# A two-layer vision tower: tap chain and loads reordered, ternary weights and layer norms on other engines

**Profile.** One profiled execution on the slowest core, in us unless ns is written; L12 is line 12 of the kernel. 1 busy time (PEld: TensorE's weight loads), 2 busy tenths in 40 slices (PEclk: granted clock), 3 DMA queues, 4 the chain that ended last, 5 costly groups with the idle time before them and its releaser, 6 DMA issues. The chain is left out here.

```text
span 382.1 us, 7705 instructions
## 1 busy us (share of the span) xinstructions
PE 324.3 (85%) x2832; PEld 253.3 (66%) x2832; DVE 298.9 (78%) x815; ACT 188.0 (49%) x327; POOL 127.5 (33%) x174
## 2 busy tenths in 40 slices
PE   1986999829798999999998987769979899988746
PEld 1875788717575778787775854547855677777425
DVE  0353299999999936856788998997995897987893
ACT  1110340100564868577845552534873778765432
POOL 4121001572835626550616301114603533324000
PEclk9997899976999999999999999999988999989978
DMA  8597205000000000000000000000000000000001
GB/s 307 209 377 311 82 1 166 0 0 1 2 1 2 3 0 3 0 4 0 2 3 29 0 2 28 2 1 29 2 3 0 2 1 30 3 2 29 27 1 57
DMA packets 4885, 16.43 MB, mean 43 GB/s; under 512 B 448, under 2 KB 2672, under 8 KB 4464
## 3 DMA queue, kind: packets, MB, share of 16 engines
q1 hardware_dynamic: 4336, 15.14, 10.4%
q10 hardware_dynamic: 512, 0.80, 0.6%
HBM read 13.84 MB, written 2.10 MB: 42 GB/s over the span
## 5 line engine op out<-in xcount | busy, mean ns | idle before, releaser
L888 DVE SCALAR_TENSOR_TENSOR o<-v,taps,o 128x64 f32<-128x64 f32 (+14 forms) x240 | 85.1, 426 | 0.0
L608 PE MATMUL banks<-wp_sb,xT 128*128 128x256 f32 x192 | 51.9, 432 | 12.2 <-DMA xT<-in_x 12.2
L608 PEld LDWEIGHTS banks<-wp_sb,xT 128*128 128x128 f32 x192 | 41.3, 220 | 19.4 <-issue 12.8
L374 POOL TENSOR_SCALAR ve<-mv 128x2 f32<-128x2 f32 x32 | 8.4, 262 | 134.1 <-DVE mv L791 133.8
L401 POOL TENSOR_SCALAR q_blocks<-qT,by_part_sb 128x512 f32<-128x512 f32 x32 | 24.4, 778 | 39.3 <-ACT qT L492 39.3
L799 DVE TENSOR_SCALAR z<-h,mv,rstd 128x256 f32<-128x256 f32 x64 | 28.4, 488 | 8.0 <-POOL rstd L377 7.8
L568 PE MATMUL banks<-zT,attn_sb 128*128 128x256 f32 x128 | 30.9, 387 | 0.8 <-issue 0.8
L423 ACT ACTIVATE zT<-banks 128x512 f32<-128x512 f32 x24 | 14.0, 594 | 34.7 <-PE banks L618 33.1
L568 PE MATMUL banks<-zT,mixer_sb 128*128 128x256 f32 x128 | 30.1, 383 | 0.8 <-issue 0.8
L410 POOL TENSOR_SCALAR att_blocks<-att,by_part_sb 128x512 f32<-128x512 f32 x32 | 23.1, 741 | 15.7 <-issue 10.0
L540 ACT ACTIVATE gated<-banks,qs 128x512 f32<-128x512 f32 x32 | 21.8, 684 | 12.3 <-PE banks L744 12.2
(11 more groups left out here) (147 smaller groups left out, 689.1 us busy)
## 6 DMA issues: line engine op xcount, KB each, us to landing
xT<-in_x SPq DMA_DIRECT2D x8, 768.0 KB, 5.7
q_blocks<-in_w_gate_up SPq DMA_DIRECT2D x1, 2048.0 KB, 8.9
out<-h SPq DMA_DIRECT2D x8, 256.0 KB, 2.1
att_blocks<-in_w_down SPq DMA_DIRECT2D x1, 1024.0 KB, 10.9
attn_sb<-in_attn SPq DMA_DIRECT2D x1, 1024.0 KB, 12.9
wp_sb<-in_w_patch SPq DMA_DIRECT2D x1, 768.0 KB, 4.6
mixer_sb<-in_mixer SPq DMA_DIRECT2D x1, 768.0 KB, 10.7
v_sb<-in_v SPq DMA_DIRECT2D x1, 512.0 KB, 12.0
```

Of the source, the lines that this page charges most:

```text
L608: ins = pe.matmul(banks.at("patch", c)[:, t * HID:(t + 1) * HID], xT[c % XT_BUFS][:, k, tok(t)], wp_sb[:, k, :], start=(k == 0), stop=(k = ...
L888: link(vec.scalar_tensor_tensor(dst[:, :, lag:], src[:, :, 0:SEQ - lag], tap, dst[:, :, lag:], ALU.mult, ALU.add))
```

**Starting point.**

| | before |
|---|---|
| median of 3 runs | 379.17 us (378.07 to 381.15) |
| profiled execution, its span | 383.94 us, 382.1 us |
| mean granted TensorE clock | 0.951 |
| TensorE busy | 324.3 us (85%) |
| VectorE busy | 298.9 us (78%) |
| ScalarE busy | 188.0 us (49%) |
| GpSimd busy | 127.5 us (33%) |
| z = (h - mean) * rstd on VectorE | x64, 28.4 us |
| convolution on VectorE (line 888) | x240, 85.1 us |

**Reference program.**

```python
h = patches @ W.T + b + pos_emb
h = h + attn0(layernorm(h))   # u, v = split(silu(z @ W_uv)); o = causal convolution of v along the
                              # 16 tokens with taps t; (u * o) @ W_o
h = h + ffn0(layernorm(h))    # gelu(z @ U1 @ V1 + b1) @ U2 @ V2 + b2
h = h + attn1(layernorm(h))   # 16 heads; r = relu(centred scores / mean abs)^4, row-normalised
h = h + ffn1(layernorm(h))    # rows and weights quantised: ternary w_gate, w_up, w_down
# taps of the convolution, the same for all images (position n, 16 of them):
t = silu(n * w_in); three times: t = silu((layernorm(t) * g + b) @ w_hid)
taps = (t @ w_out) * gamma ** n
# ternary weight: s = mean(abs(w)); clip(round(w / s), -1, 1) * s
```

**Change tried.** It gives all five lists a new order. The first patch weights and images are loaded in three parts each, two more input buffers are laid over `gated`, and the other loads are spread over the list of SyncE, the mixer weights behind the gate and up weights. The chain of the taps waits for its own small loads only and stands further ahead. The ternary weights are made by ScalarE (scale and round, and the last step) and VectorE (clip) in place of GpSimd. The four layer norms are applied by ScalarE as `h * rstd + shift`, with `shift = -mean * rstd` from two more GpSimd operations each. TensorE starts with seven multiplications of ones, and a bank read by `hida`/`hidb` is given free by their own semaphore, without ScalarE waiting for itself.

```diff
-H_BUFS, XT_BUFS = 5, 2
+H_BUFS, XT_BUFS = 5, 4
 PE_TEXT = """
-    patch.0:0 patch.1:1 patchb.0 tturn0.0:2 patchb.1 tmm0.0 patch.2:3 turn0.0:4 tturn1.0 turn0.1:5 patchb.2
-    tmm1.0 v.0:6 patch.3:7 turn0.2:0 tturn2.0 patchb.3 tmm2.0 u.0:1 tturn3.0 v.1:4 tmm3.0 turn0.3:5 u.1:3
...
+    patch.0:0 tturn0.0:1 patchb.0 tmm0.0 patch.1:2 patch.2:3 turn0.0:4 tturn1.0 patchb.1 tmm1.0 patchb.2 v.0:5
+    u.0:6 turn0.1:7 tturn2.0 patch.3:0 tmm2.0 turn0.2:4 v.1:2 tturn3.0 u.1:3 tmm3.0 v.2:5 wsum.0:6 u.2:7
...
 SP_TEXT = """
-    xload.0 xload.1 xload.2 xload.3 xload.4 xload.5 xload.6 xload.7 store.0 store.1 store.2 store.3 store.4
-    store.5 store.6 store.7
+    xload.0 lposb.0 lrest.0 xload.1 xload.2 lattn.0 lv1.0 lraw.0 lmix.0 xload.3 xload.4 xload.5 xload.6 ldown.0
+    llow.0 xload.7 store.0 store.1 store.2 store.3 store.4 store.5 store.6 store.7
...
+                if op == "xload" and c == 0:
+                    for i in range(3):
+                        sp.dma_start(wp_sb[:, 2 * i:2 * i + 2, :], w_patch[:, 2 * i:2 * i + 2, :]).then_inc(first_landed[i], 16)
+                        sp.dma_start(xT[0][:, 2 * i:2 * i + 2, :], x[0, :, 2 * i:2 * i + 2, :]).then_inc(first_landed[i], 16)
...
 # GpSimd, rs
                     pool.tensor_scalar(ve[g][:, :], mv[g][:, :, 1], EPS, None, ALU.add).then_inc(var_eps, 1)
                     var_count += 1
+                    pool.tensor_scalar(shift[g][:, :], mv[g][:, :, 0], -1.0, None, ALU.mult).then_inc(shift_ready[n], 1)
                     pool.wait_ge(var_eps, var_count)
                     pool.tensor_tensor(rstd[g][:, :], ve[g][:, :], half_pow[:, :], ALU.pow).then_inc(rstd_ready[n], 1)
+                    pool.wait_ge(rstd_ready[n], c + 1)
+                    pool.wait_ge(shift_ready[n], 2 * c + 1)
+                    pool.tensor_tensor(shift[g][:, :], shift[g][:, :], rstd[g][:, :], ALU.mult).then_inc(shift_ready[n], 1)
...
-                elif op.startswith("tern"):
-                    pool.tensor_scalar(w, w, winv[:, n:n + 1], ROUND, ALU.mult, ALU.add).then_inc(tern_step, 1)
-                    pool.wait_ge(tern_step, 2 * n + 1)
-                    pool.tensor_scalar(w, w, ROUND + 1.0, ROUND - 1.0, ALU.min, ALU.max).then_inc(tern_step, 1)
-                    pool.wait_ge(tern_step, 2 * n + 2)
-                    pool.tensor_scalar(tern[TERNARY[n]], w, -ROUND, 1.0, ALU.add, ALU.mult).then_inc(tern_done, 1)
...
 # ScalarE
+                elif op.startswith("ta"):
+                    act.activation(w, w, ACT.Copy, bias=ROUND, scale=winv[:, n:n + 1]).then_inc(tern_scaled, 1)
+                elif op.startswith("tern"):
+                    act.wait_ge(tern_clipped, n + 1)
+                    act.activation(tern[TERNARY[n]], raw[TERNARY[n]], ACT.Copy, bias=-ROUND).then_inc(tern_done, 1)
+                elif op in ("z0", "z1", "z2", "z3"):
+                    n, g = int(op[-1]), c % H_BUFS
+                    if c >= Z_BUFS[n]:
+                        act.wait_ge(*banks.full(f"turn{n}", c - Z_BUFS[n]))
+                    act.wait_ge(shift_ready[n], 2 * c + 2)
+                    for t in range(TT):
+                        ins = act.activation(z[n][c % Z_BUFS[n]][:, t, :], h[g][:, t, :], ACT.Identity,
+                                             bias=shift[g][:, t:t + 1], scale=rstd[g][:, t:t + 1])
+                    ins.then_inc(z_ready[n], 1)
...
-                    act.wait_ge(hid_ready, FF * c + 4 * (group + 1))
-                    act.sem_inc(banks.out_of(src, c, 0), 1)
-                    act.sem_inc(banks.out_of(src, c, 1), 1)
...
 # TensorE
+            pe.wait_ge(cleared, 1)
+            for _ in range(7):
+                pe.matmul(banks.at("patch", 0)[:, 0:P], ones[:, :], ones[:, :], start=True, stop=True)
...
 # VectorE
-                return [vec.tensor_scalar(slot[:, t, :], h[g][:, t, :], mv[g][:, t, 0:1], rstd[g][:, t:t + 1],
-                                          ALU.subtract, ALU.mult) for t in range(TT)]
...
+                elif op.startswith("tb"):
+                    vec.wait_ge(tern_scaled, n + 1)
+                    vec.tensor_scalar(w, w, ROUND + 1.0, ROUND - 1.0, ALU.min, ALU.max).then_inc(tern_clipped, 1)
```

More of the change, by code:

```diff
@@ L57 @@
[L57 to L71, removed]
@@ L72 @@
-    t4b.6:7 t4a.7:5 t4b.7:6 db.6 da.7:0 db.7
+    patch.0:0 tturn0.0:1 patchb.0 tmm0.0 patch.1:2 patch.2:3 turn0.0:4 tturn1.0 patchb.1 tmm1.0 patchb.2 v.0:5
+    u.0:6 turn0.1:7 tturn2.0 patch.3:0 tmm2.0 turn0.2:4 v.1:2 tturn3.0 u.1:3 tmm3.0 v.2:5 wsum.0:6 u.2:7
+    patch.4:4 patch.5:2 patch.6:1 patchb.3 patchb.4 patchb.5 wo.0:3 wo.1:5 patch.7:7 turn0.3:6 patchb.6
+    turn1.0:0 turn0.4:4 v.3:3 turn1.1:6 u1.0:5 v.4:0 u1.1:4 u.3:3 ffa.0:56 u.4:4 patchb.7 ffb.0:56 wo.2:3 u2.0:4
+    u2b.0 ffa.1:56 v2.0:0 ffb.1:34 u2.1:5 turn1.2:6 u2b.1 u1.2:3 v2.1:4 turn2.0:0 ffa.2:56 k.0:3 q.0:0 ffb.2:45
@@ new lines @@
+    turn2.1:6 u2.2:3 wo.3:0 k.1:6 scores.0:4 q.1:5 turn1.3:0 wo.4:6 sumsa.0:4 u2b.2 sumsb.0 scores.1:5 v2.2:6
+    turn1.4:0 spread.0:3 sumsa.1:4 vv.0:5 sumsb.1 vv.1:6 u1.3:3 turn2.2:5 av.0:4 k.2:6 u1.4:0 q.2:3 proj.0:5
+    ffa.3:34 spread.1:6 vv.2:0 ffb.3:56 scores.2:3 u2.3:4 av.1:0 u2b.3 turn3.0:5 proj.1:6 v2.3:3 g0.0:04
+    sumsa.2:5 sumsb.2 g1.0:63 g2.0:05 turn2.3:6 g3.0:43 spread.2:0 k.3:6 turn3.1:4 q.3:3 vv.3:0 av.2:5 t4a.0:3
+    g0.1:40 t4b.0:3 da.0:4 g1.1:06 db.0 g2.1:35 scores.3:0 g3.1:64 proj.2:3 ffa.4:56 sumsa.3:2 turn0.5:0 sumsb.3
@@ new lines @@
+    ffb.4:45 v.5:6 u.5:0 t4a.1:3 spread.3:4 t4b.1:5 u2.4:2 turn3.2:6 da.1:0 u2b.4 av.3:4 db.1 v2.4:3 g0.2:52
+    proj.3:6 g1.2:45 g2.2:30 turn2.4:4 wo.5:3 k.4:1 turn0.6:4 g3.2:05 q.4:2 turn1.5:3 v.6:1 u.6:4 u1.5:6 vv.4:0
+    ffa.5:23 t4a.2:5 scores.4:6 t4b.2:4 turn3.3:1 ffb.5:23 da.2:0 u2.5:5 db.2 sumsa.4:4 u2b.5 sumsb.4 v2.5:1
+    g0.3:62 g1.3:35 g2.3:07 wo.6:6 turn0.7:3 g3.3:01 v.7:7 turn2.5:3 spread.4:4 u.7:0 k.5:6 turn1.6:7 q.5:1
+    vv.5:3 u1.6:0 av.4:4 ffa.6:12 wo.7:7 ffb.6:56 proj.4:3 u2.6:0 u2b.6 scores.5:4 turn1.7:1 v2.6:2 t4a.3:7
@@ new lines @@
+    u1.7:5 t4b.3:6 sumsa.5:0 ffa.7:34 sumsb.5 ffb.7:12 da.3:5 turn3.4:7 db.3 turn2.6:6 spread.5:3 u2.7:4 k.6:0
+    u2b.7 q.6:1 v2.7:2 g0.4:75 av.5:6 vv.6:3 scores.6:0 turn2.7:4 proj.5:1 k.7:2 sumsa.6:7 q.7:3 sumsb.6 vv.7:6
+    turn3.5:5 g1.4:40 g2.4:12 scores.7:3 g3.4:75 sumsa.7:6 spread.6:4 g0.5:10 sumsb.7 g1.5:23 g2.5:75 av.6:4
+    g3.5:21 spread.7:7 proj.6:6 t4a.4:5 t4b.4:4 av.7:0 da.4:2 db.4 proj.7:7 turn3.6:1 g0.6:35 g1.6:64 g2.6:02
+    t4a.5:1 g3.6:73 t4b.5:5 da.5:6 turn3.7:4 db.5 g0.7:17 g1.7:53 g2.7:04 g3.7:21 t4a.6:5 da.6:0 t4b.6:3 t4a.7:2
@@ L73 @@
+    t4b.7:4 db.6 da.7:6 db.7
 """
 ACT_TEXT = """
[L75 to L78, removed]
@@ L84 @@
-    zt2.7 sqa.6 s3.4 sqb.6 xqt.5 ke.7 qe.7 s0.5 qa.7 s1.5 gqa.4 s2.5 sabs.7 s3.5 gqb.4 sqa.7 sqb.7 aa.6 yt.6
-    aa.7 gqa.5 gqb.5 yt.7 xqt.6 s0.6 s1.6 s2.6 s3.6 xqt.7 s0.7 s1.7 s2.7 s3.7 gqa.6 gqb.6 gqa.7 gqb.7
+    tsilu.0 tdecay.0 tact0.0 z0.0 zt0.0 wabs0.0 tact1.0 wabs1.0 z0.1 vs.0 z0.2 us.0 zt0.1 tact2.0 zt0.2 vs.1
+    wabs2.0 us.1 vs.2 us.2 ta0.0 ta1.0 z0.3 ta2.0 z1.0 zt0.3 z0.4 zt1.0 zt0.4 z1.1 vs.3 zt1.1 tern0.0 low.0
+    low.1 tern1.0 hida.0 us.3 us.4 vs.4 hidb.0 tern2.0 low2.0 hida.1 z1.2 hidb.1 zt1.2 low2.1 z2.0 low.2 zt2.0
@@ new lines @@
+    hida.2 ke.0 z2.1 qe.0 qa.0 zt2.1 hidb.2 ke.1 z1.3 sabs.0 sqa.0 qe.1 sqb.0 qa.1 zt1.3 low2.2 z1.4 sabs.1
+    sqa.1 sqb.1 aa.0 z2.2 zt1.4 low.3 zt2.2 yt.0 ke.2 low.4 qe.2 qa.2 hida.3 aa.1 z3.0 sabs.2 hidb.3 yt.1 sqa.2
+    low2.3 sqb.2 xqt.0 s0.0 z3.1 s1.0 z2.3 s2.0 zt2.3 s3.0 aa.2 qe.3 xqt.1 qa.3 gqa.0 s0.1 ke.3 gqb.0 yt.2 s1.1
+    s2.1 sabs.3 s3.1 sqa.3 sqb.3 z0.5 hida.4 zt0.5 hidb.4 z3.2 vs.5 us.5 gqa.1 aa.3 gqb.1 low2.4 xqt.2 yt.3 s0.2
+    z2.4 s1.2 s2.2 zt2.4 z0.6 ke.4 zt0.6 s3.2 z1.5 qe.4 zt1.5 qa.4 z3.3 low.5 us.6 vs.6 hida.5 gqa.2 sabs.4
@@ new lines @@
+    gqb.2 xqt.3 hidb.5 sqa.4 sqb.4 low2.5 s0.3 s1.3 s2.3 z0.7 zt0.7 z2.5 s3.3 vs.7 zt2.5 z1.6 us.7 aa.4 zt1.6
+    qe.5 ke.5 qa.5 low.6 yt.4 hida.6 hidb.6 z1.7 low2.6 sabs.5 zt1.7 z3.4 sqa.5 low.7 sqb.5 gqa.3 gqb.3 hida.7
+    z2.6 hidb.7 xqt.4 zt2.6 aa.5 ke.6 low2.7 qe.6 qa.6 s0.4 z2.7 yt.5 sabs.6 zt2.7 sqa.6 sqb.6 ke.7 z3.5 qe.7
+    qa.7 xqt.5 s1.4 s2.4 sabs.7 s3.4 sqa.7 sqb.7 aa.6 s1.5 s0.5 s2.5 yt.6 s3.5 aa.7 gqa.4 gqb.4 z3.6 yt.7 xqt.6
+    s0.6 s1.6 z3.7 gqa.5 s3.6 gqb.5 s2.6 xqt.7 s0.7 s1.7 s2.7 s3.7 gqa.6 gqb.6 gqa.7 gqb.7
@@ L98 @@
[L98 to L102, removed]
+    tap0.0 tstat0.0 tnorm0.0 sgn.0 tgamma.0 tcopy0.0 embed.0 tstat1.0 tnorm1.0 tcopy1.0 embed.1 tstat2.0 embed.2
@@ new lines @@
+    tnorm2.0 tcopy2.0 tcopy3.0 ttaps.0 conva.0 conva.1 convb.0 convb.1 convc.0 convc.1 convd.0 convd.1 gateo.0
+    gateo.1 wmean.0 embed.3 embed.4 addwo.0 conva.2 addwo.1 convb.2 tb0.0 convc.2 tb1.0 convd.2 conva.3 gateo.2
+    convb.3 tb2.0 convc.3 addwo.2 conva.4 addv2.0 convb.4 convd.3 addv2.1 gateo.3 convc.4 kpar.0 convd.4 gateo.4
+    addwo.3 kpar.1 mask.0 addwo.4 den.0 mask.1 addv2.2 smul.0 vpar.0 den.1 vpar.1 kpar.2 addproj.0 smul.1 vpar.2
```

(153 more changed lines are left out.)

31 lines of the change are left out of this document (4 added, 27 removed).

**After the run.** The kernel now needs 5.9% less time.

The change takes the kernel from 380.16 us (median of four runs; 379.17 was that of the first three) to 356.60 us, a ratio of 0.941 with a 95% interval of 0.9325 to 0.9495. The profiled execution of after took 356.55 us, its span is 354.8 us, 27.3 us less than before. That of before, with 383.94 us, was 3.8 us slower than its median, so differences between the two traces add up to 27.3 us and not to the 23.6 us of the medians.

A forecast was written before the change was run, and what follows sets the result against it. TensorE was taken to bound 120 to 160 us, VectorE 80 to 100 and 200 to 240, late taps the start; gains of 12 (taps), 1 (first load), 6 and 7 us make 26 of 379.2: 353 us, range 341 to 367.

The forecast's parts named there:

- Taps and first loads: Before the first convolution: tap chain put ahead saves 12 us, first operands loaded in thirds save 1 us.
- The first projection: At the kernel's start: the first patch projection starts some 2 us sooner, partly the same gain as the taps'.
- The convolution stage: In 70 to 120 us: about 6 us gained from norms gone and a faster clock, less the clips.
- norms gone: VectorE gets rid of the layer norm applications, 25.5 us of its time after 75 us alone.
- a faster clock: In 70 to 120 us: TensorE's granted clock, 0.74 from 80 to 100 us, rises; part of the 6 us there.
- three clips: VectorE takes on three clips of the ternary weights, about 5 us, set against the gain in 70 to 120 us.
- GpSimd's trade: GpSimd sheds the ternary passes and gains two small operations a norm: about even.
- The later stage: In 200 to 280 us, where VectorE sets the pace at first: about 7 us gained, until TensorE limits there too.
- The other side: Each norm reaches its transpose 1 us later on 32 occasions, eating the gain: 384 us; chance of slower 0.04.
- ScalarE's 64 applications: ScalarE pays for 64 norm activations of some 0.47 us, about 30 us, and has room, above all early.

**Why the prediction was right, and where its sum was not.**

The main cause of the measured 23.6 us (380.16 to 356.60) is that the part of the kernel up to the end of the first five convolutions, which VectorE limits, got shorter, by 28 us in the two profiled executions: it starts 12.9 us sooner, because the taps are ready at 35.9 instead of 48.8 us, and its stage takes 67.4 instead of 82.8 us, above all because nine GpSimd passes over 2048 elements a partition no longer hold a VectorE step each. Nothing is gained net behind it: those 250 us are 1.0 us longer. The spans of the two profiled executions differ by 27.3 us and not by 23.6, since that of before was 3.8 us slower than its median.

- Taps and first loads were forecast at 13 us in all; in the traces they give 12.9 us. With the first convolution alone held back by 14.1 us, the changed kernel took 370.8 us and its span grew by 14.2 us, so an earlier start passes through to the end, as the prediction had it. The size was right with some luck: in the slow execution of before TensorE ran from 35 to 40 us at a granted clock of 0.50 (1.2 of 2.4 GHz), after it had been busy for 1.95 of the 5 us ahead of that, and in two other runs with the old head the taps came 2.0 and 2.3 us earlier. Against those the gain is 10.6 to 10.9 us. Which part of the new head gave how much wasn't tried.
- The first projection was forecast some 2 us sooner; it starts 3.3 us sooner, and as forecast that is part of the same gain.
- The convolution stage was forecast at 6 us, from norms gone and a faster clock less three clips; it gave 15.4 us. This is the step that failed. The sum put GpSimd's trade, ternary passes shed and two small operations a norm gained, at "about even", as if GpSimd's time were a cost to GpSimd alone. But in the trace of before a convolution step of 208 elements took 2.06 us beside a pass and 0.42 us without, and over the nine passes VectorE lost 14.9 us. With nothing but the ternary weights moved, the kernel before took 369.9 us instead of 379.2, its stage 72.6 us instead of 82.8, and it took no more (369.6 us) when GpSimd's list was filled up with small powers for as long: it is the held VectorE steps and not GpSimd's queue. The Trainium skill says the same in "SBUF — State Buffer", section "Who interferes with whom": a VectorE instruction with two inputs in SBUF contends with a GpSimd instruction that reads SBUF, and the loser waits for the whole of the other's instruction. The trace agrees for these long passes, at 1.7 us a step, and not for the powers of 128x2, beside which no convolution step took longer.
- The norms were rightly counted in this stage: their 6.3 us of VectorE's time left it, and with them back on VectorE the changed kernel's stage took 71.1 instead of 67.4 us. VectorE's clips were put at 5 us and took 3.6 (three of 1.21 us). The faster clock gave next to nothing: the granted clock of the stage rose from 0.94 to 1.00, as TensorE's idle time in it went from 13.7 to 2.1 us, but with the first convolution held back it was 0.90 and the stage took only 1.0 us more.
- The later stage, 200 to 280 us, was forecast at 7 us; net it gave nothing. The norms do count behind the convolution stage: put back on VectorE, the changed kernel took 365.0 us, 8.4 us more, of which by its trace 3.5 us arose there. Against this, TensorE, which did 65.3 instead of 69.1 us of work in the shorter convolution stage, had 4.7 us more still to do behind it (222.9 against 218.2 us busy), and its idle time there fell only from 31.9 to 28.2 us. Which parts of the new order leave those 28 us wasn't tried.
- The other side, each norm 1 us later at the transposes on 32 occasions, came only in small part. (32 us on 353 would be 385, not the 384 of the prediction.) Over the whole span TensorE waited 7.0 us for z, 12.9 before; but 10.5 of those 12.9 lay in the convolution stage with its held VectorE, and behind it the wait rose from 2.4 to 5.8 us.
- ScalarE's 64 applications were put at 30 us by an activation of the same shape that takes a bias for each partition; with a scale too they took 34.9 us, 595 ns each. It had the room. The Trainium skill has a price for this in "ScalarE: Activation LUTs", section "What ACT_TABLE_LOAD costs": each operand of one value a partition adds about 93 ns. The trace of after agrees: the 469 ns of the keys (one such operand) and the 553 ns of the queries (two) are 84 ns apart. The 42 ns from there to 595 aren't explained by it; z is read from SBUF, keys and queries from PSUM, and no run tried that alone.

So the total, 353 forecast and 356.6 measured, is near by luck in part: one term was right, one was 9 us too small for want of a mechanism, and one was 7 us too large, and the last two nearly cancel. The single effects don't add up either: held taps 14 us, ternary weights back 15 us and norms back 8 us are more than the 23.6 us gained. In the changed order a late GpSimd alone costs as much as the ternary passes: with small powers in its list the changed kernel took 371.5 us, with the ternary passes back 371.9 us. ScalarE's fixed list puts a norm that waits for GpSimd ahead of an eviction that the convolution needs, and VectorE waited 7.0 us for that eviction: part of what the order gains is lost as soon as one engine runs late.
